# An adaLN attention and mixture-of-experts block on eight cores: bias products placed first, values waiting per head, one gate product, second biases in the output's bank

## The diff under test

The first bias products of the first attention are issued after the first warm-up products, ahead of the modulation columns. The value projection becomes a slot of the attention's list. `weighted_values` waits ahead of each head instead of once for a group of four. The four products for the gates, scales and shifts become one over 512 columns. The second biases are multiplied by the gate `gb` on GpSimd early on, and their product goes straight into the output's banks, ahead of the last expert's second half; the final products then add to those banks. A bank copy on ScalarE and an addition on GpSimd go away. The warm-up counts (`CLOCK`, `PE_HOLD`, `TAIL`) and the slot lists of TensorE, ScalarE and VectorE have new values (only TensorE's counts and value slots are shown).

```diff
@@ schedule constants
-CLOCK = (27, 1, 9, 1, 54, 9, 4, 20, 10)
-PE_HOLD = ({2: 7, 3: 7, 5: 3, 42: 2, 48: 11},
-           {2: 12, 5: 2, 15: 10, 30: 4, 39: 2, 44: 9})
-TAIL = ((10, 3), (11, 4))
...
-PE_SLOTS = (51, 47)
...
-PE_MOD = ({20: 0, 21: 1, 25: 2, 26: 3},
+CLOCK = (13, 3, 9, 1, 56, 7, 12, 14, 16)
+PE_HOLD = ({0: 5, 2: 6, 6: 7, 40: 1, 42: 2, 48: 7},
+           {3: 5, 6: 2, 16: 10, 30: 6, 45: 8})
+TAIL = ((5, 0), (16, 0))
...
+PE_SLOTS = (49, 48)
...
+PE_V_PROJ = ({2: 0},
+             {2: 0})
...
+PE_MOD = ({21: 0},
           {})
-PE_VALUES = ({32: 0, 37: 1, 46: 2, 49: 3},
-             {21: 0, 34: 1, 41: 2, 45: 3})
...
+PE_VALUES = ({30: 0, 35: 1, 44: 2, 47: 3},
+             {22: 0, 35: 1, 42: 2, 46: 3})
...
@@ -385,6 +385,7 @@
             pool.wait_ge(x_landed, 16)
             pool.tensor_tensor(x_gabo[:, :, :], x_in[:, :, :], over_tiles(ga_bo[:, :]), ALU.add).then_inc(x_gabo_done, 1)
             pool.tensor_tensor(gate_diag[:, :], ident[:, :], mod[:, GB, :], ALU.mult).then_inc(diag_done, 1)
+            pool.tensor_tensor(b2_rows[:, :], b2_rows[:, :], mod[0:2 * E, GB, :], ALU.mult).then_inc(b2_gated, 1)
 
             pool.wait_ge(norm_done[0], 2)
             pool.wait_ge(f_done, NT)
@@ -404,9 +405,6 @@
             pool.tensor_tensor(base[:, :, :], x1[:, :, :], xf2_gb[:, :, :], ALU.add).then_inc(base_done, 1)
             for e in range(1, E - 2):
                 accumulate(e)
-            pool.wait_ge(b2_done, 1)
-            pool.wait_ge(acc_done, E - 3)
-            pool.tensor_tensor(moe_b2[:, :], moe[:, :], b2_sum[:, :], ALU.add).then_inc(moe_b2_done, 1)
 
         @block.scalar
         def _(act):
@@ -591,8 +589,6 @@
                     act.wait_ge(ew_bc_full, m + 1)
                     act.activation(ew_bc[:, 2 * m:2 * m + 2, :], turn_bank[:, :].rearrange("p (e t) -> p e t", e=2),
                                    ACT.Copy).then_inc(ew_bc_done, 1)
-            act.wait_ge(b2_full, 1)
-            act.activation(b2_sum[:, :], turn_bank[:, 0:T], ACT.Copy).then_inc(b2_done, 1)
             act.wait_ge(result_done, 2)
             act.dma_start(out_v[:, 1, :], result[:, 1, :]).then_inc(stored, 16)
 
@@ -848,9 +844,9 @@
                     weigh(2)
                 if e >= 4:
                     weigh(e - 1)
-            dve.wait_ge(moe_b2_done, 1)
+            dve.wait_ge(acc_done, E - 3)
             dve.wait_ge(weighted_done, E - 1)
-            dve.tensor_tensor(moe_b2[:, :], moe_b2[:, :], weighted[:, E - 2, :], ALU.add).then_inc(moe_b2_done, 1)
+            dve.tensor_tensor(moe[:, :], moe[:, :], weighted[:, E - 2, :], ALU.add).then_inc(acc_done, 1)
             weigh(E - 1)
             dve.wait_ge(base_done, 1)
             for t in range(NT):
@@ -867,8 +863,21 @@
                     n -= m
 
 
+            def first_biases(L):
+
+                if L == 0:
+                    pe.wait_ge(cols_in, 16)
+                    pe.wait_ge(pool_setup, 2)
+                else:
+                    pe.wait_ge(cols_free, HEADS)
+                for a, bias in (("q", BQ1), ("k", BK1)):
+                    pe.matmul(first_bank[a][:, 0:T], ident[:, :], cols[:, bias + L:bias + L + 1].to_broadcast([P, T]),
+                              start=True, stop=True)
+
             pe.wait_ge(warm_zeroed, 1)
             keep_clock(CLOCK[0])
+            first_biases(0)
+            keep_clock(CLOCK[1])
             pe.wait_ge(silu_done, 1)
             pe.wait_ge(wmod_in[0], 16)
             for m in range(2):
@@ -883,16 +892,6 @@
                 for t in range(NT):
                     pe.wait_ge(norm_done[t], normed)
                     pe.transpose(xT_bank[t][:, 0:P], xn[n][:, t, :], ident[:, :]).then_inc(xT_full, 1)
-
-            def first_biases(L):
-
-                if L == 0:
-                    pe.wait_ge(cols_in, 16)
-                else:
-                    pe.wait_ge(cols_free, HEADS)
-                for a, bias in (("q", BQ1), ("k", BK1)):
-                    pe.matmul(first_bank[a][:, 0:T], ident[:, :], cols[:, bias + L:bias + L + 1].to_broadcast([P, T]),
-                              start=True, stop=True)
 
             def project(L):
 
@@ -921,6 +920,8 @@
                     ins.then_inc(done, 1)
 
             def project_v(L):
+                if L == 0:
+                    pe.wait_ge(mod_cols_done, 2)
                 for t in range(NT):
                     ins = pe.matmul(av_bank[:, C * t:C * (t + 1)], hT[L][:, P * t:P * (t + 1)], w_in[L][:, 2 * C:3 * C],
                                     start=True, stop=True)
@@ -996,16 +997,16 @@
                 if L == 0:
 
                     pe.wait_ge(mod_done, 1)
-                if L == 0 and GH * g < POOL_MASKED:
-                    pe.wait_ge(masked, (GH * g + GH) // 2)
-                else:
-                    pe.wait_ge(cols_free, L * HEADS + GH * g + GH)
                 if g:
                     pe.wait_ge(y_sb_done, L * GROUPS + g)
                 if g == GROUPS - 1:
                     pe.wait_ge(rows_free, 2 * (L * HEADS + HEADS))
                 for n in range(GH * g, GH * g + GH):
                     c = n % GH
+                    if L == 0 and n < POOL_MASKED:
+                        pe.wait_ge(masked, n // 2 + 1)
+                    else:
+                        pe.wait_ge(cols_free, L * HEADS + n + 1)
                     p = probs[:, n % RING, :, :].rearrange("p t q -> p (t q)")
                     for t in range(NT):
                         of_queries, at = (P, T) if L == 0 and t == 1 else (0, T * t)
@@ -1024,15 +1025,12 @@
                     ins = pe.transpose(q_bank[:, P * t:P * (t + 1)], y_sb[done % 2][:, P * t:P * (t + 1)], ident[:, :])
                 ins.then_inc(y_full, 1)
 
-            def modulation(m):
-
-                if m == 0:
-                    pe.wait_ge(silu_done, 2)
-                    pe.wait_ge(wmod_in[1], 16)
-                    pe.wait_ge(v_done, 1)
-                ins = pe.matmul(av_bank[:, C * m:C * (m + 1)], silu_bc[:, :], wmod[:, C * (2 + m):C * (3 + m)], start=True, stop=True)
-                if m == 3:
-                    ins.then_inc(mod_full, 1)
+            def modulation():
+
+                pe.wait_ge(silu_done, 2)
+                pe.wait_ge(wmod_in[1], 16)
+                pe.wait_ge(v_done, 1)
+                pe.matmul(av_bank[:, :], silu_bc[:, :], wmod[:, 2 * C:6 * C], start=True, stop=True).then_inc(mod_full, 1)
 
             def hold_clock(L, n, stacks):
 
@@ -1045,12 +1043,13 @@
 
             def attention(L):
                 project(L)
-                project_v(L)
                 keep_clock(CLOCK[3 + 3 * L])
                 stacks = 1
                 for slot in range(PE_SLOTS[L]):
                     hold_clock(L, PE_HOLD[L].get(slot, 0), stacks)
-                    if slot in PE_ROWS[L]:
+                    if slot in PE_V_PROJ[L]:
+                        project_v(L)
+                    elif slot in PE_ROWS[L]:
                         scores_rows(L, PE_ROWS[L][slot])
                     elif slot in PE_COLS[L]:
                         scores_cols(L, PE_COLS[L][slot])
@@ -1064,7 +1063,7 @@
                     elif slot in PE_TURN[L]:
                         y_transposes(L, PE_TURN[L][slot])
                     elif slot in PE_MOD[L]:
-                        modulation(PE_MOD[L][slot])
+                        modulation()
 
                 pe.wait_ge(shift_done, L * GROUPS + GROUPS)
                 hold_clock(L, TAIL[L][0], GROUPS)
@@ -1086,8 +1085,6 @@
                                     start=False, stop=True, skip_group_check=True)
                 ins.then_inc(wo_full, 1)
 
-            first_biases(0)
-            keep_clock(CLOCK[1])
             xT(0, 1)
             attention(0)
             first_biases(1)
@@ -1169,8 +1166,11 @@
 
             def second_biases():
 
+                pe.wait_ge(b2_gated, 1)
                 pe.wait_ge(ew_bc_done, E // 2)
-                pe.matmul(turn_bank[:, 0:T], b2_rows[:, :], ewT[:, :].bitcast(F32), start=True, stop=True).then_inc(b2_full, 1)
+                pe.wait_ge(hid_done, (E - 1) * NJ + 1)
+                for t in range(NT):
+                    pe.matmul(out_bank[t][:, 0:C], ewT[:, P * t:P * (t + 1)].bitcast(F32), b2_rows[:, :], start=True, stop=True)
 
             def spread_weights(m):
 
@@ -1188,25 +1188,25 @@
                 up(e)
                 if 3 <= e < 3 + E // 2:
                     spread_weights(e - 3)
-                if e == E - 1:
-                    second_biases()
                 down(e - 1)
                 if e == 1:
 
                     pe.wait_ge(ew_step, 1)
                 if e == 2:
                     turn_weights()
+            second_biases()
             down(E - 1)
 
 
             pe.wait_ge(diag_done, 1)
 
-            pe.wait_ge(moe_b2_done, 2)
-            for n, part in enumerate((moe_b2, weighted[:, E - 1, :])):
+            pe.wait_ge(acc_done, E - 2)
+            for n, part in enumerate((moe, weighted[:, E - 1, :])):
```

(63 more changed lines are left out.)

## The program it belongs to

```python
mod = (_silu(c) @ wmod).reshape(8, 6, 1, -1)
sa, ca, ga, sb, cb, gb = (mod[:, i] for i in range(6))
ga = (2 * (ga >= 0) - 1) * maximum(abs(ga), 0.25)      # gb likewise
h = _layernorm(x) * (1 + ca) + sa
x = x + ga * causal_attention(h, Wq, bq, Wk, bk, Wv, bv, Wo, bo)
h = _layernorm(x) * (1 + cb) + sb
# ffn(h): a second, not causal attention on layernorm(h, g1, b1), then
y = h + attention(_layernorm(h, g1, b1)) @ w_o + b_o
u = _layernorm(y, g2, b2n)
topv, topi = top_k(u @ gate_w + gate_b, 2)
ew = sum(one_hot(topi, 8) * softmax(topv)[..., None], axis=1)
hid = relu(einsum('td,edf->etf', u, W1) + b1[:, None, :])
out_e = einsum('etf,efd->etd', hid, W2) + b2[:, None, :]
x = x + gb * (y + einsum('etd,te->td', out_e, ew))
```

## The kernel as it stood

| | before |
|---|---|
| time, median of 3 runs | 110.53 us (110.19 to 114.84) |
| profiled execution's own time | 110.3 us |
| its span, slowest core | 108.1 us |
| TensorE busy | 100.9 us (93%) |
| VectorE, ScalarE, GpSimd busy | 63.2, 59.4, 53.8 us |
| chain that ended last, TensorE's share | 84% |
| warm-up products of TensorE | 18.6 us in 67 instructions |

### Profiler output for the unedited kernel

One profiled execution on the slowest core, in us unless ns is written; L12 is line 12 of the kernel. 1 busy time (PEld: TensorE's weight loads), 2 busy tenths in 40 slices (PEclk: granted clock), 3 DMA queues, 4 the chain that ended last, 5 costly groups with the idle time before them and its releaser, 6 DMA issues.

```text
span 108.1 us, 2073 instructions; the slowest of 8 cores (105.8 to 108.1 us)
## 1 busy us (share of the span) xinstructions
PE 100.9 (93%) x727; PEld 73.4 (68%) x727; DVE 63.2 (59%) x183; ACT 59.4 (55%) x144; POOL 53.8 (50%) x63
## 2 busy tenths in 40 slices
PE   6699999999999799999999999887999999999991
PEld 2277667767676475575766765363879989899880
DVE  5801876754630629379886462225399866677571
ACT  5803512647765313561484987424696879777700
POOL 6470299942222430699999999980500002420410
PEclk9999999999999999999999999999999999999999
DMA  2999983350000000002450000000000000000001
GB/s 64 164 222 222 328 288 97 141 194 3 0 0 9 0 0 0 3 0 24 170 185 15 0 0 6 0 0 0 0 0 0 9 0 0 0 3 0 0 0 49
DMA packets 3338, 5.93 MB, mean 55 GB/s; under 512 B 624, under 2 KB 2176, under 8 KB 3328
## 3 DMA queue, kind: packets, MB, share of 16 engines
q1 hardware_dynamic: 3040, 5.72, 18.7%
q10 hardware_dynamic: 288, 0.09, 0.3%
HBM read 5.68 MB, written 0.13 MB: 54 GB/s over the span
## 4 chain that ended last, share of the span: by engine, by line
PE 84%; DVE 8%; ACT 3%; issue 2%; DVEq 0%; ACTq 0%
PE bank L1158 11%; PE bank L1113 10%; PE bank L866 9%; PE bank L1012 7%; PE bank L950 4%; PE bank L969 4%; PE bank L920 3%; PE bank L953 3%; PE bank L988 3%; PE bank L894 2%; PE bank L949 2%; PE bank L985 2%; PE bank L964 2%; PE bank L903 2%; PE bank L1024 2%
## 5 line engine op out<-in xcount | busy, mean ns | idle before, releaser
L497 ACT ACTIVATE probs<-bank 128x384 f32<-128x384 f32 (+1 forms) x32 | 16.5, 542 | 6.4 <-PE bank L986 4.7
L866 PE MATMUL bank<-warm 128*128 128x512 bf16 (+3 forms) x67 | 18.6, 388 | 1.2 <-DVE warm L602 1.1
L340 POOL TENSOR_TENSOR W_low<-W,W_high 128x1024 fp32r<-128x1024 f32 x8 | 18.9, 2360 | 0.6
L337 POOL TENSOR_TENSOR W_high<-W,one 128x1024 fp32r<-128x1024 f32 x8 | 15.2, 1894 | 5.4 <-DMA W<-in_experts 5.4
L571 ACT ACTIVATE probs<-bank,cols 128x256 f32<-128x256 f32 x32 | 13.3, 467 | 4.8 <-PE bank L1113 4.8
L805 DVE TENSOR_TENSOR k_stack<-probs,q_stack 128x512 fp32r<-128x512 f32 x16 | 11.7, 737 | 5.6 <-ACT q_stack L578 5.3
L701 DVE TENSOR_REDUCE peak<-bank 128x2 f32<-128x512 f32 x16 | 10.5, 690 | 3.9 <-PE bank L954 3.3
L866 PEld LDWEIGHTS bank<-warm 128*128 128x128 bf16 x67 | 6.5, 105 | 7.2 <-issue 1.7
L1158 PE MATMUL bank<-q_stack,W_high 128*128 128x256 f32 x32 | 9.8, 308 | 0.1
L1113 PE MATMUL bank<-h_high,W_high 128*128 128x256 f32 x32 | 9.3, 293 | 0.0
L1158 PE MATMUL bank<-q_stack,W_low 128*128 128x256 f32 x32 | 9.0, 282 | 0.0
(11 more groups left out here) (198 smaller groups left out, 245.3 us busy)
## 6 DMA issues: line engine op xcount, KB each, us to landing
W<-in_experts SPq DMA_DIRECT2D x8, 512.0 KB, 5.1
ew_bc<-in_w_first SPq DMA_DIRECT2D x2, 128.0 KB, 4.5
wmod<-in_L_wmod SPq DMA_DIRECT2D x1, 256.0 KB, 4.7
w_in<-in_w_in SPq DMA_DIRECT2D x1, 192.0 KB, 3.8
w_in<-in_L_ffn_w_qkv SPq DMA_DIRECT2D x1, 192.0 KB, 5.5
rows_bc<-in_rows SPq DMA_DIRECT2D x1, 132.0 KB, 4.0
x_in<-in_x SPq DMA_DIRECT2D x1, 128.0 KB, 2.3
wmod<-in_L_wmod SPq DMA_DIRECT2D x1, 128.0 KB, 3.7
```

The lines of the kernel that those rows point to most:

```text
L337: pool.tensor_tensor(W_parts[0][:, e, :], W[:, e % W_RING, :], one[:, 0:1].to_broadcast([P, WIDE]), ALU.mult).then_inc(w_high, 1)
L340: pool.tensor_tensor(W_parts[1][:, e, :], W[:, e % W_RING, :], W_parts[0][:, e, :], ALU.subtract).then_inc(w_low, 1)
L497: act.activation(p[:, 0:width], col_bank[n % 2][:, 0:width], ACT.Exp, scale=SCALE).then_inc(cols_free, 1)
L866: pe.matmul(ps[:, 0:P * m], warm[:, :], warm[:, None, :].to_broadcast([P, m, P]), start=True, stop=True)
```

## Expected

The chain of waits is TensorE for 84% of the span, so its queue was taken as the bound. Terms 1.4 + 0.4 + 1.1 + 0.3 - 0.3 = 2.9 us, 2.6 kept: 110.5 - 2.6 = 107.9 us, range 106.6 to 109.6.

## Measured

Change in run time: -0.48%.

The changed kernel took 109.78 us, median of 19 runs (108.97 to 110.25), beside 110.23 us for the kernel before in the same rounds: a ratio of 0.9952, 95% interval 0.9931 to 0.9973. That is 0.5 us faster, well clear of the noise and far less than the 2.6 us that were forecast. In a few executions one core shows a lower granted clock and takes some per cent longer; the ratios leave these out.

A forecast was written before the change was run, and what follows sets the result against it.

The forecast's parts named there:

- the 2.9 us in the sum: Whole kernel: head 1.4, gates 0.4, values 1.1 and tail 0.3 us gained, less 0.3 us for warm-up; 2.6 us kept.
- The head: Start of the kernel: biases of 1.71 us leave the chain, modulation columns start about 0.3 us late; 1.4 us gained.
- The step that failed most: Last value groups: a wait per head lets three quarters run early; about 0.8 us, perhaps 0.3 in the first attention.
- The value projection: Projection put into a slot of the attention: moves work and removes none, with no term in the sum.
- The gates' product: Gates: one product streams the same 2048 columns in about 0.9 us, against about 1.3 for four; 0.4 us gained.
- The tail: End of the kernel: cheaper bias product and no GpSimd addition beside the last split; together 0.3 us gained.
- one of its two terms: Tail: bias product from 0.69 to perhaps 0.5 us; GpSimd addition gone, where VectorE needed 1.14 instead of 0.7 us.
- The longer warm-up ahead of the first expert: Ahead of the first expert: warm-up grows from ten blocks, 0.54 us on the chain, to sixteen; 0.3 us lost.
- The condition that I had written behind the sum: Head: the 1.4 us holds if the clock rises no later against the work than now.
- The rival that I had priced at 111 us: TensorE: shorter warm-ups let its clock drop or rise late, costing 3 us; slower by over 2% was given 0.04.

## Looking back

### Why the forecast of 2.6 us came to 0.5 us

**The main cause.** The kernel became faster by its new head and by nothing else, and the head brought 0.5 us to the time in place of 1.4. Of the 2.9 us in the sum, 1.5 us were expected behind the head, and nothing of it came: with the head of the kernel before and all the rest of the change the kernel took 1.0019 times the time before (0.9978 to 1.0060), while the new head alone, put into the kernel before, took 109.78 us, as the whole change does. "The head" is here the bias products moved ahead of the modulation columns, with thirteen blocks of warm-up in place of 27. The step that failed most is that with a wait per head three quarters of the last group of values would run before the last exponentials, worth 0.8 us, and 0.3 us more in the first attention. The four heads of a group run side by side on TensorE. With three of the four heads left out of the kernel before, the group took 1.05 us instead of 1.09, and the kernel 110.46 us beside 110.36. Whoever starts three heads early still waits for the fourth, and it lasts as long as all four. With the group's wait put back, the work behind the first row scores grew by 0.22 us in the traces, and the time didn't rise (109.57 us): that is all that the wait per head was worth. The page "TensorE: Matmul & The Clock Gate" of the Trainium skill says in its Part 3, "Packing small matmuls — row/col tiling", that the array can be addressed in tiles, with a tile position per instruction, and that several products then run concurrently in it. The trace agrees, with sixteen products of 379 ns in 1.09 us.

**The value projection** was said to move work and remove none, and so to be neutral. By the chain of waits it cost time, though no run moved it alone. Ahead of the row scores of the first attention it filled 0.44 us of a wait for the stacks: without it the first score starts only 0.07 us earlier after the last projection (0.54 against 0.61 us). In the slot it takes 0.45 us on the chain. The 0.37 us between them cancel most of the 0.46 us that the waits per head (0.22) and the tail (0.24) give. The second attention, whose projection went into a slot too, kept 0.02 us of the 0.11 that its waits per head give (32.70 to 32.68 us).

**The gates' product**, forecast at 0.9 us and so at a gain of 0.4, took 1.10 us in one where 1.3 us were counted for four. The first attention, from its first row scores to its end, took 28.96 us after and 28.65 before; the projection explains 0.45 us of growth and the waits per head 0.12 us of gain, so 0.02 us are left for the gates and all changed slots and counts. That the saved time went into waits between the slots is argued from this remainder; no run changed the gates alone.

**The tail** was sized rightly at 0.3 us and gave 0.24 (32.50 to 32.26 us), but by one of its two terms: the bias product costs 0.71 us, as the 0.69 before. The gain is TensorE's stall, which went with the GpSimd addition (the subtraction beside it took 0.69 us, from 1.14): the last 24 products of the experts took 3.30 us on the chain before and 1.44 + 1.62 = 3.06 us after. The output products behind them took the same, 0.90 and 0.89 us. That the addition slowed the subtraction is argued from their overlap in the trace before; no run took it out alone.

**The longer warm-up ahead of the first expert** was to cost 0.3 us and cost nothing: it grew from 0.54 to 0.86 us and the first expert's first pieces shrank from 1.77 to 1.46. The trace shows why. TensorE waits there for ScalarE to write the high half of the input. In both kernels the first product starts 0.55 us after the transposes ahead of the warm-up end (75.65 to 76.20 us, and 74.77 to 75.32 us), 0.06 us after that high half is written, and the twelve products end 1.77 us later. The six more blocks lay in that wait, and the chain of waits only counts more of it as warm-up.

**The head** was forecast at 1.4 us by a sum: biases of 1.71 us off the chain, modulation columns 0.3 us late. On the slowest cores of the two traces the last projection ended 1.1 us earlier (11.5 to 10.4 us). The condition that I had written behind the sum, "if the clock rises no later against the work than now", did not hold. The biases waited for their columns, which landed at 3.1 to 3.7 us by core and not at 3.14 on all; TensorE stood idle for up to 1.05 us ahead of them; they took 2.08 us; and the modulation columns started at 5.3 to 5.9 us, from 4.8 to 5.2. With 22 or 27 blocks of warm-up in place of thirteen, which leave a pause of 0.18 us at most, the same kernel took 108.8 us, 1.0 us less. With thirteen blocks and the pause TensorE's clock rose at 6.5 to 9.2 us; with 22 or 27 blocks it rose at 3.8 to 7.1 us on the cores that have a record of it. The rival that I had priced at 111 us, a clock that rises late for want of warm-up, was thus at work at a third of its price, inside a gain.

**What stays open.** Of the head's gain, about 0.8 us don't reach the time. The slowest span fell by 1.4 us in the median of the runs (108.6 to 107.2), the time by 0.5 us; time less slowest span went from 1.76 to 2.55 us. Run by run this difference is no constant that a head sets. In the kernel before it is 1.7 to 1.9 us in 17 of 18 runs, in the changed kernel 1.8 to 2.9. With the new head alone it was 2.64 us in the median, with 27 blocks, where no core waits for its columns, 2.4. With the old head and the rest of the change it was 1.8 in the median but 2.5 and 2.7 in two of eight runs; with the changed kernel and one wait per group of four heads it was 2.07 in the median and 1.7 in three of eight. So late columns are not its reason, it comes more often with the new head, and what sets it in a run is not shown. Cores that don't start together would do this, once the slowest span no longer belongs to the core that ends last; the cores' traces share no clock, and no run here shows it.

### What to carry to other kernels

Before splitting a wait, look whether the products behind it run one after the other or side by side: sixteen of 379 ns in 1.09 us are one unit, and its last member sets its end. Work of TensorE that lies in a wait is free, and to move it onto the chain costs its whole length (0.07 us saved, 0.45 us paid, by the traces). In the first microseconds of a kernel like this one keep TensorE without a pause until its clock has risen, even if real work starts later for it: nine blocks more of warm-up made this kernel 1.0 us faster.

### What the runs showed of the hardware

The eight cores of one run of the kernel before differ by 2.3 us (105.8 to 108.1 us), nearly all of it ahead of the first row scores, and it goes with when TensorE's clock rises. In the kernel before, the modulation columns took 0.68 to 0.71 us on three cores, where the upper level came early, and 1.20 to 1.23 us on the others; those three started their row scores at 9.5 to 9.8 us, the others at 11.3 to 11.8. Behind that point all cores took the same 93.86 us, but for one that lost 0.8 us in the first attention. The time is that of the slowest of eight, so an early rise on three cores is worth nothing; with 22 or 27 blocks of warm-up in the changed kernel all spans were 106.7 us or less. The page "TensorE: Matmul & The Clock Gate" of the Trainium skill says in Part 1, "What's actually happening", that "the default state is throttled, and activity releases the throttle". The traces agree: on the slowest core of the kernel before, the biases of the first attention took 1.71 us on the chain of waits, and the same products of the second attention half of it:

```profile
40.48 0.87 PE bank L894 x4
```
